# One product for decay, beta and gate rows; the last stage written out, its weights loaded a stage earlier

## The edit

- Projection: Wf1, Wo1 and Wg stand side by side in one weight tile of 80 columns, and one product (4 matmuls of 512 columns) and one copy to SBUF replace the two products and two copies for Wf1 and Wg. The 32 gate rows (xn @ Wo1) of all blocks are stored to a scratch tensor `g1`.
- Chunk stage: ScalarE issues the loads of Wout, Wo2 and ln_w in the first item, and GpSimd multiplies Wout by ln_w once.
- Last stage: written out without a loop. It reads g1 whole, so x is neither loaded nor normalised nor transposed nor multiplied by Wo1 there; the gates come two pairs ahead of the output; o has three buffers, psO two; each load is issued on its own wait; yn is no longer multiplied by ln_w.

```diff
@@ project
-    wf1, wf2, wg = sb("wf1", [P, KD, HD]), sb("wf2", [HD, D]), sb("wg", [P, KD, H])
+    wsm, wf2 = sb("wsm", [P, KD, G0 + H]), sb("wf2", [HD, D])       # G0 = 2 * HD
...
+            sp.wait_ge(g1_ready.sem, g1_ready.at(n, 1) + 1)
+            sp.dma_start(scratch["g1"][:, bass.ds(..., BT)], g1).then_inc(stored_g, 16)
...
-                    take(f1[:], ACT.Copy, rows=HD)
-                    take(yg[:], ACT.Copy, rows=H)
+                    act.wait_ge(stored_g, n * 16 + 1)
+                    take(small[0:G0 + H], ACT.Copy, rows=G0 + H)
...
-                    product(bank_a(), lambda kd: wf1[:, kd, :], HD).then_inc(act_psum.sem, 1)
-                    product(bank_a(), lambda kd: wg[:, kd, :], H).then_inc(act_psum.sem, 1)
+                    product(bank_a(), lambda kd: wsm[:, kd, :], G0 + H).then_inc(act_psum.sem, 1)
                     pe.wait_ge(act_free.sem, act_free.at(n, KD + 1 + 3) + 1)
                     for g in range(NG):
                         ps = bank_d()
                         nc.tensor.matmul(ps[:], wf2[:, g * P:(g + 1) * P], f1, start=True, stop=True)
@@ chunks
+            pool.wait_ge(weights_in, (2 * NG + HG) * 16 + 1)
+            for h in range(KD):
+                pool.tensor_scalar(weights["wout"][:, h], weights["wout"][:, h], weights["lnw"][:, h:h + 1], None, ALU.mult)
...
+                    if isinstance(i, int) and i == 0 and p == 2:
+                        load_weights()          # 12 DMA issues on ScalarE
@@ finish, vector engine
-            def both(j, i, par, j1, i1, par1):
-                y_variance(out, j, par)
-                x_variance(gt, j1, i1, par1)
-                y_rows(out, j, par)
-                x_rows(gt, j1, par1)
-                add(j, i, par)
+            variance(0)
+            for j in range(PAIRS):
+                normalised(j)
+                if j + 1 < PAIRS:
+                    variance(j + 1)
+                if j:
+                    add(j - 1)
+            add(PAIRS - 1)
@@ finish, tensor engine
-            def both(j, i, par, j1, i1, par1):
-                y_transposes(j)
-                x_transposes(j1)
-                outputs(j)
-                gates(j1)
+            gates(0)
+            gates(1)
+            for j in range(PAIRS):
+                transposes(j)
+                if j + 2 < PAIRS:
+                    gates(j + 2)
+                outputs(j)
@@ finish, scalar engine
+            for j in range(PAIRS):
+                rsqrt(j)
+                turned(j)                       # waits for o_f of j - 1 as well
+                if j:
+                    store(j - 1)
+                if j + 2 < PAIRS:
+                    gates(j + 2)
@@ finish, loads
+            for j in range(2, PAIRS):
+                if j + 1 < PAIRS:
+                    sp.wait_ge(yn_r, j - 2 + 1 + 1)
+                    load_o(j + 1)
+                sp.wait_ge(res_r, j - 2 + 1 + 1)
+                load_r(j)
```

More of the change, by code:

```diff
@@ L39 @@
 MBQ = 2 * RWQ
+G0 = 2 * HD
 NOQ = (OUT0 // QT) * NG
@@ L143, in _ @@
             pool.memset(ones_bd[:], 1.0).then_inc(made, 1)
-            pool.memset(spread[:], 0.0).then_inc(made, 1)
+            pool.memset(spread_all[:], 0.0).then_inc(made, 1)
             pool.wait_ge(made, 3)
@@ L149, in _ @@
                                base=0, pattern=[[-HD, HG], [0, HD]], channel_multiplier=1).then_inc(made, 1)
-            pool.affine_select(out=spread[:], in_=spread[:], compare_op=ALU.not_equal, fill=-1.0,
+            pool.wait_ge(made, 5)
+            pool.affine_select(out=spread, in_=spread, compare_op=ALU.not_equal, fill=-1.0,
                                base=0, pattern=[[-HG, NG], [-1, HG], [0, HD]],
@@ L196, in project @@
     xb, xq = sb("xb", [P, KD, BT], BF16), sb("xq", [P, KD, BT], BF16)
-    f1 = sb("f1", [HD, BT])
-    yg, bg, beta = sb("yg", [H, BT]), sb("bg", [H, BT]), sb("beta", [H, BT])
+    small = sb("small", [P, BT])
+    f1, g1, yg = small[0:HD], small[HD:G0], small[G0:G0 + H]
+    bg, beta = (sb(m, [P, BT])[G0:G0 + H] for m in ("bg", "beta"))
     kr, k2, kn, av = (sb(n, [P, NG, BT]) for n in ("kr", "k2", "kn", "av"))
@@ L248, in project @@
     stored_y = sem("stored_rows")
-    stored_k, stored_a, stored_v, stored_lf, stored_q = (sem(f"stored_{n}") for n in ("k", "a", "v", "lf", "q"))
+    stored_k, stored_a, stored_v, stored_lf, stored_q, stored_g = (sem(f"stored_{n}") for n in ("k", "a", "v", "lf", "q", "g"))
+    g1_ready = Count(sem("gate_rows_ready"), 1)
     act_self, pool_self = sem("act_steps"), sem("pool_steps")
@@ L1029, in body, with load_weights @@
                     act.wait_ge(lanes_free, i * NL + NB_IN + NB_X + 3 + 1)
+            def load_weights():
+                for g in range(NG):
+                    rows = slice(g * HD, (g + 1) * HD)
+                    act.dma_start(weights["wout"][rows], Wout_d[g * P:(g + 1) * P, :].rearrange("(h v) n -> v h n", h=HG)).then_inc(weights_in, 16)
+                    act.dma_start(weights["lnw"][rows], lnw_d[g * P:(g + 1) * P].rearrange("(h v) -> v h", h=HG),
+                                  allow_slow_non_contiguous=True).then_inc(weights_in, 16)
+                for h in range(HG):
+                    act.dma_start(weights["wo2"][:, h * P:(h + 1) * P].rearrange("r (g v) -> r g v", g=NG),
+                                  Wo2_d.rearrange("r (g h v) -> r h g v", g=NG, h=HG)[:, h]).then_inc(weights_in, 16)
             def last():
@@ L1314, in finish @@
     ident = consts["ident"]
[L1315 to L1331, removed]
@@ L1332, in finish @@
-    yn_r, yT_f, yT_r, o_f, res_r = (sem(m) for m in ("yn", "yT_full", "yT", "o_full", "res"))
-    dve_gate, dve_out = sem("dve_gate_steps"), sem("dve_out_steps")
-    passed_sp, passed_dve = sem("passed_sp"), sem("passed_dve")
+    wout, wo2 = weights["wout"], weights["wo2"]
+    OBUF = 3
+    o = sb("o", [P, OBUF, 2, D])
+    r, res, gate = (sb(m, [P, 2, 2, D]) for m in ("r", "res", "gate"))
+    g1 = sb("g1", [HD, T])
+    yn = sb("yn", [P, 2, D])
+    ynT = sb("ynT", [P, KD, 2, P])
+    stats = [[sb(f"{m}{b}", [P, 2, c]) for m, c in (("st", 6), ("mv", 2), ("ve", 1), ("lnv", 1), ("rs", 1), ("nt", 1))]
+             for b in range(2)]
@@ new lines, in finish @@
+    psY, psG, psO0, psO1 = (ctx.enter_context(nc.psum_tensor(f"f_ps{m}", [P, 2 * 512], F32)) for m in ("Y", "G", "O0", "O1"))
+    psO = (psO0, psO1)
+    g1_in, o_in, r_in = [sem(f"gate_rows_in{b}") for b in range(2)], [sem(f"o_in{b}") for b in range(OBUF)], [sem(f"r_in{b}") for b in range(2)]
+    stored = [sem(f"rows_stored{b}") for b in range(2)]
+    g_f, g_r, gated = sem("gate_full"), sem("gate"), sem("gated")
+    var, ln, rs_r, yn_r = sem("var"), sem("ln"), sem("rs"), sem("yn")
+    yT_f, yT_r, o_f, res_r = sem("yT_full"), sem("yT"), sem("o_full"), sem("res")
@@ L1335, in finish @@
+    dve_var, dve_rows, passed_dve = sem("dve_var_steps"), sem("dve_row_steps"), sem("passed_dve")
     full, tail = divmod(NOUT, P)
     PAIRS = (full + 1) // 2
-    assert full % 2 == 1 and PAIRS % 2 == 1
+    assert full % 2 == 1 and tail
     sems.prime(nc)
[L1340 to L1353, removed]
@@ L1355, in kept, with rows @@
-    def kept(t, i, par, k, rows):
-        first = (i * 4 + 2 * par + k) * (3 * P) + 1
-        return t[bass.ds(first, 3 * rows - 2), :][0:3 * rows - 2:3, :]
+    def rows(j):
+        return (P, P) if j + 1 < PAIRS else (P, tail)
+    def kept(t, j, k, n):
+        first = (2 * j + k) * (3 * P) + 1
+        return t[first:first + 3 * n - 2:3, :]
     with nc.Block() as block:
@@ L1362, in _ @@
         def _(sp):
[L1363 to L1382, removed]
@@ L1384, in _, with load_g1, load_o @@
-            pairs(sp, body)
+            def load_g1(b, first, last):
+                sp.dma_start(g1[:, first:last], scratch["g1"][:, first:last]).then_inc(g1_in[b], 16)
+            def load_o(j):
+                for k, n in enumerate(rows(j)):
+                    t0 = (2 * j + k) * P + OUT0
+                    sp.dma_start(o[0:n, j % OBUF, k].rearrange("p (h x) -> p h x", h=HG),
+                                 scratch["o"][:, t0:t0 + n, :].rearrange("h t x -> t h x")).then_inc(o_in[j % OBUF], 16)
@@ new lines, in load_r @@
+            def load_r(j):
+                for k, n in enumerate(rows(j)):
+                    sp.dma_start(r[0:n, j % 2, k], kept(out_r, j, k, n)).then_inc(r_in[j % 2], 16)
+            load_g1(0, 0, 6 * P)
+            load_o(0)
+            load_o(1)
+            load_r(0)
+            load_g1(1, 6 * P, T)
+            load_o(2)
+            load_r(1)
+            for j in range(2, PAIRS):
[4 more added lines that the diff above has]
+                load_r(j)
@@ L1386, in _, with gates, rsqrt @@
         @block.scalar
         def _(act):
-            def rsqrt(j, stats, var, ln, rs_ready):
-                _, _, ve, lnv, rs, _ = stats
+            def gates(j):
+                act.wait_ge(g_f, j + 1 + 1)
+                if j >= 2:
+                    act.wait_ge(gated, j - 2 + 1 + 1)
```

(128 more changed lines are left out.)

108 lines of the change are left out of this document (40 added, 68 removed).

## What the kernel has to compute

```python
# x: (1, 8192, 512) f32; 16 heads of 32; T = 8192
xn = layernorm(x)
q, k, v = silu(xn @ Wq), silu(xn @ Wk), silu(xn @ Wv)
log_f = log_sigmoid(xn @ Wf1 @ Wf2)          # Wf1: (512, 32), Wf2: (32, 512)
gamma = -sigmoid(xn @ Wg)                    # Wg: (512, 16)
k = l2norm(k); a = k * gamma
# per head, over time: S1 = S + a (k S); S2 = exp(log_f) S1; S3 = S2 + a (k S2) + k v; o = q S3
out = stack([0, 0, o]).reshape(3 * T, ...)[-T:]   # rows 1, 4, 7, ... hold o of t >= 5461, the others 0
gate = sigmoid(xn @ Wo1 @ Wo2)               # Wo1: (512, 32), Wo2: (32, 512)
y = layernorm(out * gate) * ln_w             # no bias
result = x + y @ Wout + fp8_gemm(xn, kernel) + bias
```

## Where the time went without the edit

| what | value |
|---|---|
| median of 3 timed runs (lowest, highest) | 4471.57 us (4465.61, 4479.2) |
| the profiled execution: its own time, span | 4496.51 us, 4494.8 us |
| busy share of the span: PE, DVE, ACT, POOL | 82%, 55%, 43%, 14% |
| projection, 558.00 to 628.50 us: PE busy, granted clock | 69.90 of 70.50 us, 0.91 |
| chunk stage, 1200 to 4135 us: PE busy, granted clock | 2512.51 of 2935.00 us, 0.69 |
| last stage, 4209 to 4425 us: PE busy, DVE busy, ACT busy, granted clock | 116.95, 84.73, 85.39 of 216.00 us, 0.75 |

### One profiled run, no edit

How to read it: one execution, slowest core, us unless ns; L and a number is a source line. 1 busy time by engine, 2 the same in 40 slices (tenths; PEclk the granted TensorE clock), 3 DMA queues, 4 the chain that set the end, 5 groups by cost and what they waited for, 6 DMA issues and landing times. The chain is left out here.

```text
span 4494.8 us, 220692 instructions
## 1 busy us (share of the span) xinstructions
PE 3667.2 (82%) x96612; PEld 2632.9 (59%) x96612; DVE 2478.8 (55%) x4413; ACT 1930.0 (43%) x4724; POOL 643.9 (14%) x321
## 2 busy tenths in 40 slices
PE   5999399998228899999999989888888888876454
PEld 2444144443227787777777877777776777665222
DVE  3555334343596575575665676876876877000333
ACT  3666255554213434434434434555454544332342
POOL 3666345464200000000000000000000000000000
PEclk9999699999555555555555556999898988766677
DMA  2333323232334344443444544655655654222221
GB/s 73 115 115 116 121 74 117 95 114 95 128 122 159 127 160 141 141 159 136 150 148 141 168 144 140 194 177 174 192 175 161 192 171 134 81 76 58 82 81 41
DMA packets 341577, 582.85 MB, mean 130 GB/s; under 512 B 96612, under 2 KB 182544, under 8 KB 341329
## 3 DMA queue, kind: packets, MB, share of 16 engines
q1 hardware_dynamic: 338261, 574.66, 39.0%
q10 hardware_dynamic: 3068, 5.59, 0.3%
HBM read 278.86 MB, written 267.74 MB: 122 GB/s over the span
## 5 line engine op out<-in xcount | busy, mean ns | idle before, releaser
L1198 PE MATMUL c_psP<-c_scur,c_mb 64*32 64x32 f32 (+1 forms) x24832 | 933.4, 216 | 226.5 <-ACT c_scur L933 158.4
L933 ACT ACTIVATE c_scur<-c_psP 128x64 f32<-128x64 f32 x2047 | 453.9, 222 | 1347.5 <-PE c_psP L1198 1298.0
L1198 PEld LDWEIGHTS c_psP<-c_scur,c_mb 64*32 64x32 f32 (+1 forms) x24832 | 679.9, 120 | 366.9 <-issue 264.4
L1218 PE MATMUL c_psD<-c_lqx,c_rr 32*32 32x32 f32 (+1 forms) x16384 | 511.5, 233 | 190.6 <-DVEq L1103 171.9
L1251 PEld LDWEIGHTS c_psM<-c_ysb,c_ld 32*64 32x64 f32 x16384 | 477.9, 184 | 131.8 <-issue 71.8
L1218 PEld LDWEIGHTS c_psD<-c_lqx,c_rr 32*32 32x32 f32 x16384 | 391.7, 131 | 246.8 <-issue 204.8
L1251 PE MATMUL c_psM<-c_ysb,c_ld 32*64 32x32 f32 (+1 forms) x16384 | 523.3, 265 | 0.3
L1218 PE MATMUL c_psC<-c_lqx,c_r 32*32 32x16 f32 (+1 forms) x16384 | 471.7, 203 | 4.2 <-issue 4.2
L771 DVE TENSOR_TENSOR c_tmp<-c_tl 128x120 f32<-128x120 f32 (+14 forms) x480 | 408.1, 850 | 56.2 <-DVE c_rec L1122 42.1
L913 POOL COPY c_save<-c_save 128x64 f32<-128x64 f32 x34 | 13.5, 398 | 2963.4 <-ACTq L940 2960.6
L1218 PEld LDWEIGHTS c_psC<-c_lqx,c_r 32*32 32x32 f32 x16384 | 423.4, 138 | 5.2 <-issue 4.8
(11 more groups left out here) (284 smaller groups left out, 5784.9 us busy)
## 6 DMA issues: line engine op xcount, KB each, us to landing
lv_scr<-c_lv SPq DMA_DIRECT2D x128, 512.0 KB, 5.8
c_ld<-lv_scr SPq DMA_DIRECT2D x128, 512.0 KB
rec_scr<-c_rec SPq DMA_DIRECT2D x128, 384.0 KB, 4.2
c_rc<-rec_scr SPq DMA_DIRECT2D x128, 384.0 KB, 3.6
c_src<-src_scr SPq DMA_DIRECT2D x64, 656.0 KB, 6.1
c_src<-src_scr SPq DMA_DIRECT2D x64, 528.0 KB, 5.9
c_tt<-c_ttr SPq DMA_DIRECT2D x128, 256.0 KB, 2.7
gq_scr<-c_gq SPq DMA_DIRECT2D x64, 384.0 KB, 7.0
```

Source lines behind the costliest of these rows:

```text
L933: act.activation(scur[:, (k + 1) % 2], psP[:, 0:2 * HD], ACT.Copy).then_inc(s_done, 1)
L1198: last = nc.tensor.matmul(psP[side.start:side.start + w, y:y + HD], mb[side, k, h // 2, m0:m0 + w], scur[side, k % 2, h // 2 * HD:(h // 2 ...
L1218: last = nc.tensor.matmul(ps[r, o:o + n], rr[k][r, u], lqx[r, u, x:x + n], start=True, stop=True)
```

## Timing with the edit

New time over old: 0.9681, so faster.

| kernel | median us | ratio to the kernel before (95% interval) |
|---|---|---|
| before | 4475.39 | |
| changed | 4340.01 | 0.9681 (0.9655 to 0.9706) |

The change takes 3.2% or 135 us off; 224 us had been forecast, and 4340 lies above the range of 4215 to 4290. The two profiled executions differ by 153.5 us (4494.8 against 4341.3), because the one of before lay 21 us above its median and the one of after only 3.

A forecast was written before the change was run, and what follows sets the result against it. The prediction took TensorE to bound the projection and a ring through all engines to bound the last stage. 4471.6 minus 42 (projection) minus 182 (last stage) gave about 4248 us, between 4215 and 4290.

The forecast's parts named there:

- The last stage: 182 us forecast: Last stage: from 343 us to 161 us, as 33 us to first sum, 10 pairs of 12 us, 8 us last store.
- a wait for late loads: Last stage before: about 6 of a pair's 26.9 us wait for loads issued only when the sum before is made.
- TensorE would end last: Changed last stage: TensorE ends last at 11.7 us a pair, taken as 12; VectorE and ScalarE have less than 8 each.
- The projection: 42 us forecast: Projection, TensorE-bound: Wg product's 3.46 us less 0.81 us for the open f1 copy leaves 2.65 us, times 16 blocks.
- The chunk stage: no change forecast: Chunk stage: no gain or loss entered in the sum; weight loads and ln_w product cost at most a few microseconds.
- the weight loads: First chunk item: loads and the product with ln_w cost at most a few microseconds, since no state runs there yet.
- the clock in this stage as the way to lose everything: Chunk stage: TensorE's clock falling from 0.69 to about 0.64 adds some 230 us, ending near 4480 us; slower had chance 0.02.

## Looking back

### Why the prediction was right in its sign and wrong in its size

**The last stage: 182 us forecast, 175.8 measured.** This is the main cause of the result: the stage shrank from 343.2 to 167.4 us. The estimate was 33 us to the first sum, ten pairs of 12 us and 8 us for the last store; measured were 40.0, 118.4 and 9.0, with 12.5 us for a pair in the middle of the stage. The reason given for the old length was wrong. The prediction named a wait for late loads as about 6 of the 26.9 us of a pair. When the old stage was written out and only its loads were issued early, the kernel became 0.5% faster, some 21 us, and a pair took 25.5 us on average instead of 27.3, because the gate of a pair stood behind the output product of the one before it and VectorE came only 1.96 us before the load landed. What is left of the gain belongs to taking x's norm, transposes and Wo1 product out of the stage, making the gates two pairs ahead, and the weights: with the weights loaded at the start of the last stage instead, the kernel was 18 us slower, and the stretch from the last save of the state to the end was 16.5 us longer. The first two were not run apart. The prediction also said that TensorE would end last. The chain shows ScalarE and VectorE in turn, with three table loads of 1.28 us in each pair; TensorE's 11.7 us a pair lie only a little below. That the number came out is luck: the engines' busy times were compared, and the length of the chain between two engines of less than 8 us each was not.

**The projection: 42 us forecast, 7.4 measured.** The failed step is "The projection is bound by TensorE: it is busy for 69.90 of 70.50 us of a block, so a product less shortens the block." The block had a second limit of the same length. The two timelines of VectorE, before and then after, show a piece of it:

```profile
439.55 8.50 DVE L564 TENSOR_TENSOR_SCAN p_g<-p_keep,p_g 128x576 f32<-128x576 f32 x4 [0.16 <-DVE p_av L557]
448.09 2.48 DVE L525 TENSOR_SCALAR p_z<-p_psD 128x512 f32<-128x512 f32 x4
```
```profile
436.55 8.51 DVE L578 TENSOR_TENSOR_SCAN p_g<-p_keep,p_g 128x576 f32<-128x576 f32 x4
445.08 2.48 DVE L539 TENSOR_SCALAR p_z<-p_psD 128x512 f32<-128x512 f32 x4
```

In both kernels the clamp of z starts the moment the decay sums of the last block end, though in the changed one TensorE had been making its input (the Wf2 product) from 440.75 us on:

```profile
440.75 3.69 PE L623 MATMUL p_psD<-p_small,p_wf 32*128 32x512 f32 x8 [0.85 <-ACT p_small L400]
```
The ring goes: copies of k, v product, sum of squares, norm of k, the sums, the clamp, three logarithm steps on ScalarE, and again the copies of k. The Wg product is not on it. With a second 80-column product put back, TensorE did 3.4 us more in a block and the period stayed at 55.15 us. A share of 99% busy showed that TensorE had no room to spare, and not that it was the only limit. The period of a later block did not move (55.13 us against 55.15). Only the first block of each projection stage got shorter, from 55.7 to 51.0 us and from 71.4 to 67.5. Even the 7.4 us are in part chance: the chunk stage's first copy of the state on GpSimd started at 1154.2, 1154.3 and 1159.3 us in the three traces with the old projection and between 1150.1 and 1155.6 us in the five with the new one, about 4 us earlier on average. Within a block the saved time went into the open copy (0.85 us), a stretch at a clock of 0.57 and a longer wait for the copies of k.

**The chunk stage: no change forecast, 30 to 38 us lost.** The prediction asked only whether the weight loads cost anything there. They do not: without them the stage stayed slow (four items in the middle of it, from one hand-over of the state to the next, took 695.6 and 699.9 us in the two kernels without the loads, 703.6 in the changed kernel and 665.4 before). It also named the clock in this stage as the way to lose everything, and found nothing that tied it to the change. The granted clock from 1200 to 4135 us was 0.69 in both kernels; it fell only in those four items, from 0.93 to 0.89. The term that the prediction put at nothing is the place of TensorE's code, and this is the cause. The single product takes 136 instructions out of the program ahead of the stage, and in the new place the loop over five items (1,810 TensorE instructions in the compiled program) is loaded anew at each jump back: 36 transfers of code in the four items instead of 9, 41.8 us without an instruction instead of 9.2, a clock of 0.89 instead of 0.93, 703.6 us instead of 665.4. The other queue for instructions (q14) carried 179 transfers in both. It was shown from both sides: 120 idle instructions ahead of the stage made the kernel before 31 us slower, with 36 transfers; 136 idle instructions, which put the loops back where they stood before, made the changed kernel 38 us faster, 4302.08 us, with none. And the projection change alone made the kernel 0.8% slower, because the 3.8 us that it gained ahead of the chunk stage came with this loss. The place decides, but not down to the last transfer: in the old place four kernels had 0, 9, 9 and 18 of them.

The Trainium skill (Runtime: NRT & Kernel Launch, Instruction fetch mechanics) says that a sequencer's instruction memory is refilled in blocks of 16 KiB by its own DMA queue, and that a taken branch to a target outside the current window of two pages stalls until it is fetched. The traces agree on the blocks and on the stall: 97 transfers on this queue moved 1.59 MB in the changed kernel, 16.4 KB each, and the gaps lie at the jump back. They do not agree on the window of two pages: with it each jump back over 1,810 instructions would fetch code, and with the 136 idle instructions four items passed without one transfer. The same section gives TensorE room for 2,048 instructions. An estimate by that figure, with blocks of 256, made the bad starts of a loop of 1,810 instructions about 18 of 256 wide; with 24 idle instructions in the changed kernel the transfers stayed at 36 and the kernel got 37 us slower, so the measurement is against the estimate.

**The sum.** Of the 224 us forecast, 35 were missing in the projection, 30 in the chunk stage and 6 in the last stage; that is the 153.5 us between the profiled executions. The remaining 18 us are the distance of those two executions from their medians.

### What to carry to other kernels

An engine that is busy for 99% of a loop can still share the limit with a ring of waits of the same length: before pricing work taken off it, look for a place where another engine starts the moment its predecessor ends, and follow that round. Where two loops of waits meet, the wait that the chain shows is worth only its distance to the next one; here a load wait of 6 us was worth 1.8. After a change, compare the stages it did not touch as well, and read the instruction queue and the idle time put down to "issue": if they have grown, the code has moved, and idle instructions in front of the loop, in a place where the engine waits anyway, test it in one run.

### What the runs showed of the hardware

- The same TensorE loop took 653.5 to 671.9 us for four items where its code stood in the place that it had in the kernel before (0 to 18 transfers of code) and 695.6 to 703.6 us in the place of the changed kernel and 24 or 256 instructions behind that (36 transfers). A turn with a reload cost idle gaps of 6.41, 3.22 and 1.10 us, and the granted clock was 0.61, 0.66 and 0.74 in the three 10 us windows from 3120 to 3150 us and 1.00 again from 3160 to 3170 us. In one execution of the old kernel with its loads issued early, items with a reload took 171.0 and 172.3 us and items without one 162.2 and 161.5.
- In the changed projection a gap of 0.85 us, close behind one of about 1.2 us, was followed by some 4 us at about half clock (0.57 from 632 to 636 us, which is mostly the lower of the two levels, 1.2 GHz), and the k product took 15.70 us instead of 14.00; 10 of 16 blocks have it at 15.5 to 15.7. The period of a block stayed at 55.13 us all the same, as another ring sets it.
- The place matters in more than one loop: 24 idle instructions kept the reloads of the loop over five items and added reloads to the item after it (23 transfers instead of 6, 196.9 us instead of 161.2). Which starts are good is left open.
